# Gates by tanh, compact gate weights spread on chip, constants in three parts, and products on an unused bank at the start

### What is the reference?

```python
q = _causal_dwconv_silu(hs @ Wq.T, wq_conv)      # likewise k and v
beta = jax.nn.sigmoid(hs @ Wb.T)                 # 4 heads: [b, l, 4]
gamma = jax.nn.sigmoid(hs @ Wdec.T)
mix = jax.nn.sigmoid(hs @ Wmix.T + mix_bias)
o_d, _ = _delta_rule_chunkwise(q, k, v, beta)    # chunks of 32, a state of 256x256 per head
o = (1.0 - mix) * o_d + mix * _ema(v, gamma)
o = o * rsqrt(mean(o * o, -1) + EPS_RMS) * onorm_w
x = layernorm(x + o @ Wo.T)
# then: softmax over 8 experts, top 512 of 2048 tokens per expert,
# silu(x_in @ w1) @ w2, weighted scatter-add
x = layernorm(x + ffn(x))
```

### What does the change do?

- The sigmoid becomes 0.5 tanh(x/2) + 0.5: ScalarE computes the tanh with half the bias, VectorE the rest in one more pass. A one-column silu on ScalarE is put at the very start.
- The gate weights come as 16 columns instead of 128 (64 KB of float32 instead of 512 KB, by SyncE's queue, without cast); VectorE zeroes the wide tile and copies the columns into place.
- The first constants are split: 40 KB come first, 319 KB (`c3`) behind the key weight; the third part (`c2`, 414 KB) moves from behind the first weights to behind the eighth expert-weight store.
- ScalarE's cast of the first query weight moves behind the first gate.
- TensorE does 130 products of a 128x128 identity matrix with itself ahead of its first step; their result in bank 0 is not read.

```diff
@@ -74,7 +74,7 @@
 
 SIGS = [
 
-    ("d_sm", 16), ("d_h0", 16), ("d_k0", 16), ("d_q0", 16), ("d_v0", 16), ("v_st", 1), ("a_st", 1), ("d_c1", 16), ("d_c2", 16), ("d_ws", 16), ("d_wo", 16), ("d_cw", 16), 
+    ("d_sm", 16), ("d_h0", 16), ("d_k0", 16), ("d_q0", 16), ("d_v0", 16), ("v_st", 1), ("a_st", 1), ("d_c1", 16), ("d_c3", 16), ("d_c2", 16), ("d_ws", 16), ("d_wo", 16), ("d_cw", 16), 
     ("pe_G", 1), ("a_G", 1), ("v_G", 1), ("pe_GT", 1), ("v_GT", 1), ("v_GO", 1), ("v_halo", 1),
     ("pe_P", 1), ("v_P", 1), ("pe_C", 1), ("a_C", 1), ("a_sq", 1), ("pe_V", 1), ("a_V", 1),
     ("pe_ss", 1), ("v_ss", 1), ("p_ss", 1), ("pe_kt", 1), ("a_kt", 1), ("pe_gb", 1), ("a_gb", 1),
@@ -106,7 +106,7 @@
     dram("wqT", [4, 128, 2048])
     dram("wkT", [4, 128, 2048])
     dram("wvT", [4, 128, 2048])
-    dram("wsT", [128, 1024])
+    dram("wsT", [128, 128])
     dram("small", [128, 99])
     dram("woT", [128, 8192])
     dram("cwT", [128, 64])
@@ -137,13 +137,15 @@
 
     bf = ml_dtypes.bfloat16
     c1, g.d["c1_place"] = blob([
-        ("c_identf", np.eye(128, dtype=np.float32), F32),
         ("c_identb", np.eye(128, dtype=bf), BF16),
-        ("c_sel", np.repeat(sel, 128, axis=1).astype(bf), BF16),
         ("c_lorow", np.where(np.arange(128) % 32 == 16, -1.0, 0.0)[:, None].astype(np.float32), F32),
         ("c_ones_b", np.ones((128, 1), dtype=bf), BF16),
         ("c_mhalf", np.full((128, 8), -0.5, dtype=np.float32), F32),
         ("c_eps", np.tile(np.array([[EPS_L2, EPS_RMS, EPS_LN, 0.0]], dtype=np.float32), (128, 1)), F32),
+    ])
+    c3, g.d["c3_place"] = blob([
+        ("c_identf", np.eye(128, dtype=np.float32), F32),
+        ("c_sel", np.repeat(sel, 128, axis=1).astype(bf), BF16),
         ("c_maskSL", (ii > jj).astype(np.float32), F32),
         ("c_maskIU", (ii <= jj).astype(np.float32), F32),
     ])
@@ -158,6 +160,7 @@
         ("c_R", rtab.reshape(128, 512), BF16),
     ])
     g.d["c1_dram"] = nc.inline_tensor(c1, "c1_d").ap()
+    g.d["c3_dram"] = nc.inline_tensor(c3, "c3_d").ap()
     g.d["c2_dram"] = nc.inline_tensor(c2, "c2_d").ap()
 
     st = contextlib.ExitStack()
@@ -179,6 +182,7 @@
     g.d["st_hs"], g.d["st_wk"] = g.ofm[:, 0:8192].bitcast(F32), g.ofm[:, 8192:12288].bitcast(F32)
     g.d["wsg"], g.d["ghi"] = late[:, 0:1024], late[:, 1024:1536]
     g.d["gfm"] = late[:, 1536:2560].bitcast(F32)
+    g.d["wss"], g.d["hb"] = late[:, 2560:2816].bitcast(F32), late[:, 2816:2818].bitcast(F32)
     for n, k, dt, c in (("kq", 2048, BF16, 3), ("vt", 1024, BF16, 2), ("sq", 2048, BF16, 1), ("ktm", 1024, BF16, 2),
                         ("at", 512, BF16, 2), ("ys", 1024, F32, 2), ("efm", 1024, BF16, 2), ("vtm", 1024, BF16, 2),
                         ("gbs", 512, F32, 1), ("emx", 256, F32, 2), ("id2", 128, BF16, 1),
@@ -228,7 +232,7 @@
     ):
         g.d[n] = sb(n, shp, dt)
 
-    for k in (1, 2):
+    for k in (1, 2, 3):
         words = sum(-(-w * (4 if dt in (F32, I32) else 2) // 4) for _, w, dt in g.d[f"c{k}_place"].values())
         g.d[f"c{k}_s"] = sb(f"c{k}_s", [128, words], F32)
         for n, (o, w, dt) in g.d[f"c{k}_place"].items():
@@ -422,6 +426,23 @@
         T.wait_ge(g.d_hs[b].sem, g.d_hs[b].at())
 
 
+def dve_gates(g, V):
+
+    V.wait_ge(g.d_ws.sem, g.d_ws.at())
+    V.wait_ge(g.v_st.sem, g.v_st.at("zero"))
+    to = g.wsg.rearrange("p (c r) -> p c r", r=32)
+    of = g.wss.rearrange("p (c r) -> p c r", r=4)
+    V.tensor_copy(out=to[:, :, 0:3], in_=of[:, :, 0:3])
+    V.tensor_copy(out=to[:, :, 16:17], in_=of[:, :, 3:4]).then_inc(g.v_st.sem, g.v_st.up("ws"))
+
+
+def pe_warm(g, T):
+
+    T.wait_ge(g.d_c1.sem, g.d_c1.at())
+    for _ in range(130):
+        T.matmul(g.PS[0][:, 0:128], g.c_identb[:, :], g.c_identb[:, :], start=True, stop=True)
+
+
 def dve_cast(g, V):
 
     V.wait_ge(g.d_h0.sem, g.d_h0.at())
@@ -437,16 +458,21 @@
 
 def act_cast(g, A):
 
+    A.wait_ge(g.d_c1.sem, g.d_c1.at())
+    A.activation(out=g.cnt4[:, 1:2], in_=g.c_eps[:, 3:4], func=AF.Silu)
     A.wait_ge(g.d_hs[0].sem, g.d_hs[0].at())
     A.activation(out=g.hs_fm[0][:, 2048:4096], in_=g.st_hs[:, 2048:4096],
                  func=AF.Copy).then_inc(g.a_st.sem, g.a_st.up("hs"))
+
+
+def act_cast_q(g, A):
     A.wait_ge(g.d_q0.sem, g.d_q0.at())
     A.activation(out=g.wt[0], in_=g.wos.bitcast(F32)[:, 0:2048], func=AF.Copy).then_inc(g.a_st.sem, g.a_st.up("wq"))
 
 
 def pe_G(g, T, b):
     if b == 0:
-        T.wait_ge(g.d_ws.sem, g.d_ws.at())
+        T.wait_ge(g.v_st.sem, g.v_st.at("ws"))
     wait_block(g, T, b)
     ps = g.PS[g.rot.take(T, ("G", b), g.a_G, b)]
     ws = g.wsg.rearrange("p (kk m) -> p kk m", kk=8)
@@ -457,13 +483,13 @@
 
 def act_G(g, A, b):
     if b == 0:
-        A.wait_ge(g.d_sm.sem, g.d_sm.at())
+        A.wait_ge(g.v_st.sem, g.v_st.at("hb"))
     else:
         A.wait_ge(g.v_G.sem, g.v_G.at(b - 1))
         A.wait_ge(g.pe_GT.sem, g.pe_GT.at(b - 1))
     A.wait_ge(g.pe_G.sem, g.pe_G.at(b))
-    A.activation(out=g.gfm, in_=g.PS[g.rot.place["G", b]][:, 0:512], func=AF.Sigmoid,
-                 bias=g.gbias_s[:, 0:1]).then_inc(g.a_G.sem, g.a_G.up(b))
+    A.activation(out=g.gfm, in_=g.PS[g.rot.place["G", b]][:, 0:512], func=AF.Tanh,
+                 scale=0.5, bias=g.hb).then_inc(g.a_G.sem, g.a_G.up(b))
 
 
 def dve_G(g, V, b):
@@ -471,6 +497,9 @@
     if b > 0:
         V.wait_ge(g.v_G.sem, g.v_G.at(b - 1))
     V.wait_ge(g.a_G.sem, g.a_G.at(b))
+    V.tensor_scalar(out=g.gfm, in0=g.gfm, scalar1=0.5, scalar2=0.5, op0=ALU.mult,
+                    op1=ALU.add).then_inc(g.v_G.sem, g.v_G.up(b, "gate"))
+    V.wait_ge(g.v_G.sem, g.v_G.at(b, "gate"))
     V.tensor_copy(out=g.ghi, in_=g.gfm).then_inc(g.v_G.sem, g.v_G.up(b, "hi"))
     V.wait_ge(g.v_G.sem, g.v_G.at(b, "hi"))
     V.scalar_tensor_tensor(out=g.ghl[:, 512 * b:512 * (b + 1)], in0=g.ghi, scalar=g.c_lorow[:, 0:1], in1=g.gfm,
@@ -478,9 +507,9 @@
 
 
 def pe_GT(g, T, b):
-    T.wait_ge(g.a_G.sem, g.a_G.at(b))
+    T.wait_ge(g.v_G.sem, g.v_G.at(b, "gate"))
     if b == 0:
-        T.wait_ge(g.d_c1.sem, g.d_c1.at())
+        T.wait_ge(g.d_c3.sem, g.d_c3.at())
     ps = g.PS[g.rot.take(T, ("GT", b), g.v_GT, b)]
     for c in range(4):
         mm = T.transpose(ps[:, 128 * c:128 * (c + 1)], g.gfm[:, 128 * c:128 * (c + 1)], g.c_identf[:, :])
@@ -800,6 +829,8 @@
 def dve_t(g, V, n, k):
     if k == 0:
         V.wait_ge(g.p_ss.sem, g.p_ss.at(n))
+        if n == 0:
+            V.wait_ge(g.d_c3.sem, g.d_c3.at())
         if n > 0:
             V.wait_ge(g.pe_t.sem, g.pe_t.at(n - 1, LAST))
         if n > 1:
@@ -1725,6 +1756,7 @@
 
 
 def pe_program(g, T):
+    pe_warm(g, T)
     for x in order("PE"):
         if x[0] == "G":
             pe_G(g, T, x[1])
@@ -1777,8 +1809,12 @@
 
 
 def dve_program(g, V):
+    V.memset(g.wsg, 0.0).then_inc(g.v_st.sem, g.v_st.up("zero"))
     V.wait_ge(g.d_sm.sem, g.d_sm.at())
+    V.tensor_scalar(out=g.hb, in0=g.gbias_s, scalar1=0.5, scalar2=None,
+                    op0=ALU.mult).then_inc(g.v_st.sem, g.v_st.up("hb"))
     V.wait_ge(g.d_c1.sem, g.d_c1.at())
+    dve_gates(g, V)
     for i in range(6):
         diag(g, V, 0, i)
     dve_cast(g, V)
@@ -1821,6 +1857,8 @@
     for x in order("ACT"):
         if x[0] == "G":
             act_G(g, A, x[1])
+            if x[1] == 0:
+                act_cast_q(g, A)
         elif x[0] == "C":
             act_C(g, A, x[1], x[2])
         elif x[0] == "V":
@@ -1893,8 +1931,6 @@
 
 
 def pool_program(g, P):
-    P.dma_start(out=g.wsg,
-                in_=g.wsT[:, :]).then_inc(g.d_ws.sem, g.d_ws.up())
     P.wait_ge(g.d_k0.sem, g.d_k0.at())
     for b in range(1, 4):
         pool_hs(g, P, b)
@@ -1937,14 +1973,18 @@
                      (g.wvT, g.wos.bitcast(F32)[:, 2048:4096], g.d_v0)):
         Y.dma_start(out=st,
                     in_=w[0]).then_inc(d.sem, d.up())
+        if w is g.wkT:
+            Y.dma_start(out=g.c3_s[:, :], in_=g.c3_dram[:, :]).then_inc(g.d_c3.sem, g.d_c3.up())
 
 
 def sp_program(g, Y):
     Y.dma_start(out=g.small_s[:, :], in_=g.small[:, :]).then_inc(g.d_sm.sem, g.d_sm.up())
     Y.dma_start(out=g.c1_s[:, :], in_=g.c1_dram[:, :]).then_inc(g.d_c1.sem, g.d_c1.up())
+    Y.dma_start(out=g.wss, in_=g.wsT[:, :]).then_inc(g.d_ws.sem, g.d_ws.up())
     sp_first(g, Y)
-    Y.dma_start(out=g.c2_s[:, :], in_=g.c2_dram[:, :]).then_inc(g.d_c2.sem, g.d_c2.up())
     for x in range(NPC):
+        if x == 8:
+            Y.dma_start(out=g.c2_s[:, :], in_=g.c2_dram[:, :]).then_inc(g.d_c2.sem, g.d_c2.up())
         Y.wait_ge(g.d_bl[x % 2].sem, g.d_bl[x % 2].at(x))
         Y.dma_start(out=chunk_of(g.w216, x), in_=g.bnc[x % 2]).then_inc(g.d_bs[x % 2].sem, g.d_bs[x % 2].up(x))
     sp_out(g, Y)
@@ -1963,12 +2003,12 @@
 def host_in_map(inputs, core):
     f32 = np.float32
     hs = np.ascontiguousarray(np.asarray(inputs["L0_attn_hidden_states"], f32)[core])
-    ws = np.zeros((128, D), f32)
+    ws = np.zeros((16, D), f32)
     gbias = np.zeros((128, 1), f32)
     for h in range(4):
-        ws[32 * h] = ws[32 * h + 16] = np.asarray(inputs["L0_attn_Wdec"], f32)[h]
```

(7 more changed lines are left out.)

### What did one profiled run look like?

The page is one execution under the profiler, slowest core; times in us unless marked ns, Lnnn a source line. Parts: engine busy times, 40 slices in busy tenths (PEclk is TensorE's granted clock), DMA queues, the critical chain, the costliest instruction groups (busy, mean ns, idle before and its releaser), DMA issues.

```text
span 1126.6 us, 20991 instructions; the slowest of 8 cores (1103.9 to 1126.6 us)
## 1 busy us (share of the span) xinstructions
PE 976.1 (87%) x6351; PEld 524.2 (47%) x6471; DVE 503.8 (45%) x1186; ACT 529.0 (47%) x877; POOL 314.7 (28%) x419
## 2 busy tenths in 40 slices
PE   3988979899989999989702899999999999999981
PEld 1455545556555656545402344444444444444430
DVE  3456656667666667776657222120202020202362
ACT  2566657666656766778844312222221212131351
POOL 1123334444544432222101232031303021231134
PEclk9999999999999999999955899999999999999996
DMA  9986988976887775336785999999898989893894
GB/s 249 170 158 138 158 179 168 180 178 151 155 183 168 156 160 138 123 124 235 250 291 216 276 163 208 218 213 213 172 227 159 231 153 240 145 296 94 291 347 163
DMA packets 48602, 217.95 MB, mean 193 GB/s; under 512 B 6133, under 2 KB 6133, under 8 KB 39152
## 3 DMA queue, kind: packets, MB, share of 16 engines
q0 software_dynamic: 23728, 101.46, 50.8%
q1 hardware_dynamic: 24768, 115.15, 29.5%
HBM read 219.50 MB, written 67.11 MB: 254 GB/s over the span
## 4 chain that ended last, share of the span: by engine, by line
PE 64%; DMA 17%; issue 6%; DVE 5%; POOL 3%; ACT 3%; SPq 1%; DVEq 0%; POOLq 0%; ACTq 0%; another core or an unknown queue 0%
PE ps L1390 17%; PE ps L1414 17%; PE ps L516 9%; DMA w<-AR 6%; DMA AR<-w 5%; PE ps L561 3%; PE ps L1026 3%; DMA AR<-accd 2%; PE ps L593 2%; PE ps L796 1%; PE ps L786 1%; DMA AR<-wkT 1%; PE ps L1336 1%; DMA AR<-hsT 1%; DVE AR L1232 1%
## 5 line engine op out<-in xcount | busy, mean ns | idle before, releaser
L1390 PE MATMUL ps<-AR 128*128 128x512 bf16 x1000 | 226.4, 382 | 13.0 <-ACT AR L1488 11.6
L1414 PE MATMUL ps<-AR 128*128 128x512 bf16 x969 | 216.6, 379 | 1.2
L516 PE MATMUL ps<-AR 128*128 128x512 bf16 x753 | 180.2, 382 | 1.3 <-issue 0.4
L1390 PEld LDWEIGHTS ps<-AR 128*128 128x128 bf16 x1024 | 93.3, 98 | 121.3 <-issue 15.8
L1524 ACT ACTIVATE AR<-ps 128x512 bf16<-128x512 f32 x128 | 76.1, 597 | 155.5 <-PE ps L1390 153.2
L1414 PEld LDWEIGHTS ps<-AR 128*128 128x128 bf16 x992 | 95.7, 98 | 111.3
L1488 ACT ACTIVATE AR<-ps 128x1024 bf16<-128x1024 bf16 x32 | 32.7, 1023 | 188.7 <-PE ps L1336 188.5
L516 PEld LDWEIGHTS ps<-AR 128*128 128x128 bf16 x768 | 71.8, 98 | 72.8 <-issue 2.8
L1454 DVE TENSOR_SCALAR AR<-ps,gcol 128x512 f32<-128x512 f32 x48 | 33.8, 746 | 144.7 <-PE ps L1414 144.7
L1567 POOL DMA_INDIRECT accd<-AR,idxc x24 | 38.1, 1586 | 152.6 <-DVE AR L1454 104.0
L550 DVE CAST AR<-ps 128x512 bf16<-128x512 f32 x96 | 65.8, 686 | 30.6 <-PE ps L516 30.3
(11 more groups left out here) (184 smaller groups left out, 1511.8 us busy)
## 6 DMA issues: line engine op xcount, KB each, us to landing
AR<-w POOLq DMA_DIRECT2D x56, 512.0 KB, 7.4
w<-AR SPq DMA_DIRECT2D x56, 512.0 KB, 4.2
AR<-w POOLq DMA_DIRECT2D x28, 1024.0 KB, 19.4
AR<-w SPq DMA_DIRECT2D x28, 1024.0 KB
AR<-w SPq DMA_DIRECT2D x8, 2048.0 KB, 16.0
AR<-hs SPq DMA_DIRECT2D x16, 512.0 KB, 4.9
accd<-AR SPq DMA_DIRECT2D x16, 512.0 KB, 3.4
AR<-accd SPq DMA_DIRECT2D x16, 512.0 KB, 11.1
```

What stands on the lines that cost most here:

```text
L516: mm = T.matmul(ps[:, 0:512], w[:, kk, 128 * (i % 2):128 * (i % 2 + 1)], g.hs_fm[b][:, 512 * kk:512 * (kk + 1)], start=(kk == 0), stop=(kk ...
L1390: mm = T.matmul(ps[:, 0:512], w1[:, kk, 128 * (m % 4):128 * (m % 4 + 1)], xe[:, KTOP * kk:KTOP * (kk + 1)], start=(kk == 0), stop=(kk == 7))
L1414: mm = T.matmul(pss[nh][:, 0:512], g.h_fm[kk][:, 128 * tm:128 * (tm + 1)], w2[:, kk % 4, 512 * nh:512 * (nh + 1)], start=(kk == 0), stop=( ...
```

### What were the times without the change?

| | |
|---|---|
| time, median of 3 runs | 1127.25 us (1126.98 to 1129.89) |
| profiled execution: span of its slowest core | 1126.6 us (core 4; the cores 1103.9 to 1126.6) |
| TensorE matmul busy | 976.1 us, 87% |
| VectorE, ScalarE, GpSimd busy | 45%, 47%, 28% |
| chain that ended last | TensorE 64%, transfers 17%, issue 6%, VectorE 5% |
| 0 to 10 us: TensorE busy, DMA share | 0.00 us, 0.79 |
| 10 to 20 us | 2.06 us, 1.01 |
| 20 to 30 us | 10.00 us, 1.02 |

### What did the forecast say?

Where the change acts, transfers were taken to bound the kernel first, with TensorE following. Start 2.7 plus gate waits 3.9 minus VectorE pass 0.9 made 5.7 us; less 0.7 us for weight casts, the forecast was 1122.2 us (1117.5 to 1125.5).

### Faster or slower?

Run time went down by 0.51%.

The changed kernel took 1121.7 us in the median (1120.62 to 1122.99), the kernel before beside it 1128.35 us. The ratio is 0.9949, with a 95% interval of 0.9928 to 0.997: faster, by 3.4 to 8.1 us. The forecast was 1122.2 us, in a range of 1117.5 to 1125.5.

The account below looks back on a forecast made before the run.

Parts of the forecast that it names:

- its two terms: Second hidden-state block landing 2.7 us earlier; TensorE's waits behind two gates, 3.9 us, less 0.9 us for the VectorE pass.
- The gates: Around each gate: two table loads of 1.28 us vanish, TensorE's waits save 3.9 us, the VectorE pass takes back 0.9.
- The second wait: TensorE's wait of 1.79 us for ScalarE behind a gate, claimed to go when tanh shares silu's table set.
- The start: Ahead of head 0's key weight: 767 KB less, 2.4 us; behind it 0.3 us more; second block lands 2.7 us earlier.
- The early products: At TensorE's start: counted as nothing beyond keeping TensorE ready for the earlier second block.
- The other side: Up to 220 us weight-cast transfers set the pace, moved constants fall among them, gate pass adds 0.9 us: 1129 us.
- the 0.7 us that the forecast took off for this stage: From 120 to 220 us: weight casts between memory and chip may be paced by transfers, so 0.7 us less gain.
- The moved constants: Part of the rival: the moved constants (1.3 us) fall among the weight-cast transfers that set the pace up to 220 us.

### Why was the prediction right?

The forecast was 1122.2 us, the time 1121.7, and the ratio to the kernel before 0.9949 (0.9928 to 0.997). The main cause is that two parts of the change each shorten the path: the gates by tanh alone gave a ratio of 0.9955 (0.9928 to 0.9982), and the new transfers alone, with the sigmoid and without the early products, 0.9967 (0.9945 to 0.9989). That second kernel also had the early silu and the later cast of the query weight, which no run took apart. The early products alone gave 1.0027 (0.9995 to 1.0059). The three ratios multiply to 0.9949, that of the whole; with intervals of 0.3% on each this agrees and proves no more. The sum was near, but in the traces its two terms were off in opposite directions, so that it came out this near is partly luck. The timed ratios alone can't tell this: they put the gates at 2.0 to 8.1 us and the transfers at 1.2 to 6.2 us, and both terms of the forecast (3.0 and 2.7 us) lie inside.

**The gates: right in kind, sized too small.** The step was that tanh shares silu's table set, that TensorE's waits of 2.10 and 1.79 us behind ScalarE go, and that the VectorE pass gives back 0.9 us: 3.0 us net. The set is shared; ten table loads became three. With the gates alone changed, unit 5 (counted from 0, the second block of the second head) began 4.4 us earlier than before (151.6 against 156.0 us) although the second block's gate product started 0.3 us later (32.92 against 32.63). The larger part of what was missing (1.7 us, counted from the second block's gate product on) is TensorE's clock, about 1.0 us in the mean of the cores. On core 4 of the kernel before, the wait of 2.10 us, which ended at 62.67 us, was followed by a stretch from 64 to 68 us with a granted clock of 0.59, mostly at 1.2 instead of 2.4 GHz; with the gates alone changed it was 1.00. Five cores needed 30.24 to 30.38 us between the gate products of the last two blocks where two cores with the same wait and no lower clock needed 28.70, and all eight needed 26.34 with the tanh. So the table loads, less the VectorE pass, cost 2.4 us there, and on five of eight cores 1.5 to 1.7 more through the clock. The Trainium skill, "TensorE: Matmul & The Clock Gate", section "HAM oscillation — how this bites in real kernels", describes a TensorE that waits between bursts and starts the next one at the lower clock. The trace agrees in part: the clock fell to 0.59 behind this wait, but it was still 0.98 from 60 to 64 us, in which TensorE had started again.

The second wait, at the last block's gates, was not removed as the forecast had it but handed on. ScalarE is no longer late, but VectorE is: 1.70 us on core 4 of the changed kernel instead of 1.79, and with the gates alone changed 1.75 to 2.04 us on six of the eight cores (0.80 on core 4). VectorE now has one pass more ahead of the work that TensorE needs; that this pass is what makes it late was not tested.

**The start: right in kind, sized too large.** The step was that 767 KB less ahead of the key weight are worth 2.4 us, and 0.3 us more behind it, so that the second block lands 2.7 us earlier. With the transfers alone changed the key weight was cast 1.2 us earlier (16.79 against 17.99 us) and the second block's gate product started 1.4 us earlier (31.27 against 32.63); in the changed kernel it was 0.8 us (31.82). The bytes were saved, but only half of their time was. One part of what is missing is that the DMA engines stood idle for longer: the gate weights' transfer now stands ahead of the large ones in SyncE's queue, and the key weight was asked for 0.48 us later (3.40 instead of 2.92 us on core 4). From 2 to 6 us the 16 DMA engines were busy for 0.90 of the time before and for 0.78 with the transfers alone changed (mean of the eight cores), which is some 0.5 us without work. Core 4 before, then with the transfers alone changed (DMA share second from the end):

```profile
2.00:6.00 4.00, 0.00 (x0) 0.00 (x0) 0.00 (x0) 0.00 (x0) 0.32 (x1) 1.00 0.95 178
```

```profile
2.00:6.00 4.00, 0.00 (x0) 0.00 (x0) 0.57 (x4) 0.90 (x1) 0.00 (x0) 1.00 0.81 141
```

Another suspect is that transfers from behind the key weight take part of what was freed. On core 4 packets that had begun by 18 us held nearly as much in both kernels, first before, then changed:

```profile
DMA packets 927, 4.34 MB, mean 241 GB/s; under 512 B 224, under 2 KB 224, under 8 KB 480
```

```profile
DMA packets 1082, 4.24 MB, mean 236 GB/s; under 512 B 368, under 2 KB 496, under 8 KB 624
```

Up to the key weight and with it 3.83 MB were asked for before, and 3.30 MB in the changed kernel (constants, gate weights, and three transfers of 1024 KB; the gate weights before count here with the 256 KB that are written, in the forecast's 767 KB with the 512 KB that are read). So 0.5 MB of later transfers had begun by then before, and 0.9 MB in the changed kernel. But 18 us is behind the landing, and core 4 is not typical. Counted from packets that had ended when the key weight landed, in the mean of the eight cores, later transfers had moved 0.26 MB before, 0.31 MB with the transfers alone changed, and 0.53 MB in the changed kernel. So with the transfers alone they overtook hardly more than before, and don't explain the missing time; the rest of it is open. The Trainium skill, "DMA: Bandwidth & Descriptors", section "Queues, rings and completion order", says that one copy is split over up to 16 engines and that completion doesn't follow the order of issue. The trace agrees, in that 0.26 to 0.53 MB of later transfers had moved when the key weight was there.

Something that the forecast did not have made up for it. With the transfers alone changed TensorE's wait for the third block's gates was 1.79 instead of 2.10 us, and no core's clock fell behind it; from that block's gate product to the next it took 28.59 us in the mean instead of 29.75. The start's 1.4 us had become 2.5 us there. That is luck, and the time that the lower clock had cost counts in the gain of either part.

**The early products: not nothing, and up to unit 5 a cost.** The forecast counted them as zero beside the transfers. They do warm TensorE: the first gate product took at most 1.89 us instead of 3.40 to 3.57. But there was nothing to gain by it until the second block landed, and TensorE then idled for 0.7 to 2.0 us ahead of it on six cores; on the two others it had idled 2.5 and 4.5 us a step earlier, behind the cast of the value weight. On four of the eight cores the clock fell, between 30.4 and 32.7 us, ahead of the block's gate product or within 1.0 us of its start. The busy times of core 4 of the changed kernel in the two stretches around that moment (us, then PE, PEld, DVE, ACT, POOL, granted clock, DMA share, GB/s):

```profile
28.00:31.60 3.60, 1.52 (x8) 0.35 (x5) 0.96 (x2) 0.60 (x1) 0.00 (x0) 1.00 1.07 166
31.60:36.00 4.40, 4.40 (x13) 1.70 (x14) 0.43 (x1) 0.69 (x1) 0.00 (x0) 0.61 0.99 162
```

The granted clock is 1.00 up to 31.60 us and 0.61 from there to 36.00 us, and eight products took 3.06 us in place of 1.89. The four cores needed 24.01 to 24.79 us from this gate product to the next one, the others 22.95 to 23.11. With the early products left out of the changed kernel no core's clock fell there, the second block's gate product started 1.15 us earlier (30.67 us), and unit 5 2.6 us earlier (149.3 against 151.9); at unit 6 0.5 us was left (183.4 against 183.9). Added to the kernel before they moved the key weight's cast from 17.99 to 19.80 us, so they also delay the transfers. The reason is open: an extra packet of instructions is fetched in that stretch, but no run took that fetch away by itself, and the first 1 MB transfer was 0.8 us late already (12.57 instead of 11.76 us), ahead of every such packet (15.97 us at the earliest). In the changed kernel that first transfer was not late (9.67 us, and 9.80 without the early products), so the packet stays a suspect there. Whether the kernel would be faster in the end without them is not settled either: 0.9933 (0.9903 to 0.9964) against 0.9949.

**The other side.** The rival was that the weight casts between 120 and 220 us are paced by transfers and swallow the start. With the transfers alone changed the traces bear it out: unit 5 began 3.0 us earlier than before, and unit 6 at 188.3 us in both kernels (standard errors 0.5 and 0.8 us). In between GpSimd, which computes the reciprocal norms for each unit, waits for stores of expert weights (`w<-AR`), VectorE waits for GpSimd, and with the earlier start both wait longer. Core 4, GpSimd and then VectorE (in brackets the idle time ahead and what ended it), before:

```profile
158.35 0.54 POOL L1883 DMA_DIRECT2D AR<-w  x1 [7.43 <-DMA w<-AR]
...
165.08 0.61 DVE L812 SCALAR_TENSOR_TENSOR AR<-ps,cols,c_s 128x128 bf16<-128x128 f32 x2 [6.24 <-POOL cols L667]
```

and with the transfers alone changed:

```profile
156.45 0.54 POOL L1917 DMA_DIRECT2D AR<-w  x1 [8.63 <-DMA w<-AR]
...
164.18 0.61 DVE L840 SCALAR_TENSOR_TENSOR AR<-ps,cols,c_s 128x128 bf16<-128x128 f32 x2 [8.65 <-POOL cols L693]
```

The gates alone kept 3.3 of their 4.4 us at unit 6, and the whole change kept its lead (4.1 us at unit 5, 4.4 at unit 6). So the 0.7 us that the forecast took off for this stage was too little for the start by itself, while the whole change shows no loss by unit 6. Yet with the transfers alone the time fell by 0.33%, 3.7 us (1.2 to 6.2). Where that gain arises behind unit 6 is not shown, since further on the cores of one kernel lie several us apart. The moved constants, the other part of this rival, cost nothing that can be measured: with them back at the start the ratio was 0.9948 against 0.9949.

### What carries over to other kernels?

A short wait of TensorE can cost more than it shows: look at the granted clock of the stretch behind it before pricing its removal, here 2.10 us of wait and 1.5 to 1.7 us more on the cores whose clock fell. Warming TensorE ahead of its first work moved the idle time and the lower clock here to the next input, since the work in between didn't last until that input was there. Bytes taken from the head of a queue can be worth less than their share of the bandwidth: 767 KB, priced at 2.4 us, brought the weight 1.2 us forward, because for one thing the engines then stood idle while the large transfers were still being asked for. And a lead won early has to be followed through the next stage that transfers pace: 3.0 us at unit 5 was nothing at unit 6.

### What did the runs show of the hardware that was not expected?

- Of eight cores with the same wait of about 2 us, five had a lower granted clock behind it and three did not (30.24 to 30.38 us against 28.70 to 29.18 between two gate products). With the transfers alone changed the wait was 1.79 us, and the clock fell behind it on no core. The length of the wait alone doesn't decide: near 92 us in the changed kernel the granted clock was 0.58 from 93 to 97 us behind a wait of 1.70 us on core 4, and 1.00 behind one of 1.98 us on core 0.
- With 130 products of a 128x128 tile that touch no data of the kernel, a 1 MB transfer came 1.8 us later in the mean (cast at 19.80 instead of 17.99 us).
- A switch of table set between two activations that follow each other cost 1.31 us, hardly more than the load's 1.28. The timeline of ScalarE in the kernel before, core 4 (start, us):

```profile
59.44 0.69 ACT L465 ACTIVATE AR<-ps,small_s 128x512 f32<-128x512 f32 x1
60.14 1.28 ACT L573 ACT_TABLE_LOAD   x1
61.44 0.60 ACT L573 ACTIVATE AR<-ps 128x512 bf16<-128x512 f32 x1
```

The sigmoid ended at 60.13 us and the silu began at 61.44. The Trainium skill, "ScalarE: Activation LUTs", section "What ACT_TABLE_LOAD costs", adds a drain of about 1380 ns to each switch; this trace shows none between these two, and the measurement decides.
